# Value products of an attention taken two steps at a time, lead of four, second head's key units swapped in twos

### Which function is being tuned?

```python
def _L0_xattn_ref(query, key, value, wq, wk, wv, wo, mask):   # N=2, 16 heads of 16
    q, k, v = _proj(query, wq), _proj(key, wk), _proj(value, wv)
    scores = jnp.einsum('nhqd,nhkd->nhqk', q, k) / SCALE
    scores = jnp.where(mask, scores, -jnp.inf)
    attn = jax.nn.softmax(scores, axis=-1)
    out = jnp.einsum('nhqk,nhkd->nhqd', attn, v)
    ...
x = x + _L0_xattn_ref(_layernorm(x), ctx_1024, ctx_1024, ..., mask)
x = x + _L0_attn_ref(_layernorm(x), ...)     # small self-attention, 16 keys a group
x = x + _L0_ffn_ref(_layernorm(x), ...)      # 8 experts, top 2
```

### Which lines change?

The lead of the scores over the value products goes from five steps to four. The odd steps (second head of a pair) take their key units in the order 1, 0, 3, 2, 5, 4, 7, 6. Value products are issued at odd steps alone, those of the step before and of this one, one behind the other. The flag that ends an accumulation goes to the last two steps of a pair.

```diff
-LEAD_B = 5
+LEAD_B = 4
 LEAD_A = LEAD_B + PAIR_STEPS + 7
...
 def unit_of(step):
 
-    return step % PAIR_STEPS // 2
+    unit = step % PAIR_STEPS // 2
+    return unit ^ (step % 2)
...
                 for k in range(UT):
                     ins = pe.matmul(ps_v[32 * k:32 * k + D + 1, side * Q:(side + 1) * Q], V[:, n, u * UT + k, :],
                                     probs[:, g % PROBS, k * Q:(k + 1) * Q], start=(u == 0 and side == 0),
-                                    stop=(u == UNITS - 1), skip_group_check=True)
+                                    stop=(g % PAIR_STEPS >= PAIR_STEPS - 2), skip_group_check=True)
                 ins.then_inc(pv_done, 1)
...
-                if s >= 0:
+                if s >= 0 and s % 2 == 1:
+                    values(s - 1)
                     values(s)
```

### What does the profiler show before the change?

One profiled execution on the slowest core, in us unless ns is written; L12 is line 12 of the kernel. 1 busy time (PEld: TensorE's weight loads), 2 busy tenths in 40 slices (PEclk: granted clock), 3 DMA queues, 4 the chain that ended last, 5 costly groups with the idle time before them and its releaser, 6 DMA issues.

```text
span 730.2 us, 14850 instructions
## 1 busy us (share of the span) xinstructions
PE 678.5 (93%) x5836; PEld 447.6 (61%) x5836; DVE 501.5 (69%) x835; ACT 418.7 (57%) x754; POOL 396.8 (54%) x232
## 2 busy tenths in 40 slices
PE   5999975999999999999999999999979599999997
PEld 4898962455555555555555555555545478888887
DVE  5886655978888888888888888787032665555543
ACT  3544320057877777778777877787743344444431
POOL 5000005258887888788888888788732423333310
PEclk9999995559999999999999999999999699999999
DMA  8877849713445353535385845410002202222000
GB/s 314 298 279 251 303 135 200 99 31 58 81 58 86 57 88 50 93 51 91 54 156 131 131 92 75 71 23 2 1 1 87 87 0 88 87 86 86 0 0 30
DMA packets 29790, 71.38 MB, mean 98 GB/s; under 512 B 6433, under 2 KB 14114, under 8 KB 25506
## 3 DMA queue, kind: packets, MB, share of 16 engines
q1 hardware_dynamic: 29730, 70.55, 41.8%
HBM read 52.18 MB, written 18.35 MB: 97 GB/s over the span
## 4 chain that ended last, share of the span: by engine, by line
PE 73%; issue 9%; DVE 5%; ACT 4%; POOL 3%; SPq 2%; DMA 2%; ACTq 0%; DVEq 0%; POOLq 0%
PE ps_v L1054 19%; PE ps_a L1000 14%; PE ring L1040 9%; PE ring L1028 6%; PE ps_a L938 4%; PE ps_a L939 4%; PE ps_a L940 4%; PE ring L938 2%; PE ring L940 2%; PE ring L939 2%; PE ring L1064 2%; ACT up_high L630 2%; DVE xn L791 1%; DVE V L901 1%; SPq L354 1%
## 5 line engine op out<-in xcount | busy, mean ns | idle before, releaser
L791 DVE CUSTOM_DVE_ANT_0 xn<-ps_a,mask_bias 128x1024 bf16<-128x1024 f32 x256 | 312.2, 1224 | 76.4 <-PE ps_a L1000 76.4
L468 POOL TENSOR_TENSOR probs<-probs,mask_int 128x1024 int32<-128x1024 int32 x128 | 301.1, 2374 | 77.9 <-ACT probs L584 77.9
L584 ACT ACTIVATE probs<-ring 128x512 f32<-128x512 f32 x512 | 277.8, 596 | 76.2 <-PE ring L1040 63.0
L1054 PE MATMUL ps_v<-probs,V 128*17 128x256 f32 x2048 | 160.6, 387 | 2.2
L1000 PE MATMUL ps_a<-kst_late,qst 50*128 50x512 f32 x400 | 154.5, 474 | 5.6 <-DVE unit_max L791 3.0
L1040 PE MATMUL ring<-qst,kst_late 50*128 50x256 f32 x800 | 146.8, 303 | 0.0
L1000 PEld LDWEIGHTS ps_a<-kst_late,qst 50*128 50x128 f32 x400 | 63.2, 199 | 75.0 <-issue 49.0
L1040 PEld LDWEIGHTS ring<-qst,kst_late 50*128 50x128 f32 x800 | 106.2, 185 | 4.8 <-ACT probs L584 3.0
L938 PE MATMUL ps_a<-xnT_high,up_high 128*128 128x512 f32 x128 | 51.9, 405 | 10.7 <-DVE V L901 8.4
L1054 PEld LDWEIGHTS ps_v<-probs,V 128*17 128x17 f32 x2048 | 34.8, 95 | 37.7 <-issue 5.4
L904 DVE TENSOR_TENSOR hid_low<-V,hid_high 128x512 fp32r<-128x512 f32 x32 | 40.8, 1276 | 22.3 <-ACT hid_high L678 22.3
(11 more groups left out here) (182 smaller groups left out, 1023.7 us busy)
## 6 DMA issues: line engine op xcount, KB each, us to landing
kst_late<-k_parts SPq DMA_DIRECT2D x150, 128.0 KB, 4.6
k_parts<-kp SPq DMA_DIRECT2D x32, 512.0 KB, 4.1
ctx_raw<-ctx_in SPq DMA_DIRECT2D x16, 512.0 KB, 4.9
V<-up_w SPq DMA_DIRECT2D x8, 1024.0 KB, 4.9
kst_first<-k_parts SPq DMA_DIRECT2D x42, 128.0 KB, 4.5
V<-down_w SPq DMA_DIRECT2D x8, 512.0 KB, 3.9
qst<-q_parts SPq DMA_DIRECT2D x96, 16.0 KB, 4.2
V<-mask_k SPq DMA_DIRECT2D x1, 1024.0 KB, 9.0
```

What stands on the lines that cost most here:

```text
L468: pool.tensor_tensor(tile.bitcast(I32), tile.bitcast(I32), keep, ALU.mult).then_inc(pool_masked, 1)
L584: act.activation(probs[:, g % PROBS, c * 512:(c + 1) * 512], ring[:, TURN["scores", g, c] % RING, :], ACT.Exp).then_inc(ring_done, 1)
L791: dve.tensor_tensor_reduce(unused[:, a % 2 * 1024:(a % 2 + 1) * 1024], ps_a[:, a % 2, :], mask_bias[:, t, keys * 1024:(keys + 1) * 1024], ...
L1054: ins = pe.matmul(ps_v[32 * k:32 * k + D + 1, side * Q:(side + 1) * Q], V[:, n, u * UT + k, :], probs[:, g % PROBS, k * Q:(k + 1) * Q], st ...
```

### What were the times without the change?

| | before |
|---|---|
| median of 3 runs | 733.73 us |
| the profiled execution, its own time | 732.02 us |
| its span in the profile | 730.2 us |
| TensorE busy | 678.5 us, 93% |
| VectorE busy | 501.5 us, 69% |
| ScalarE busy | 418.7 us, 57% |
| GpSimd busy | 396.8 us, 54% |
| granted TensorE clock, 150 to 500 us | 0.98 |
| TensorE busy, 150 to 500 us | 347.73 of 350 us |
| chain that ended last, share of TensorE | 73% |

### What did the forecast say?

The prediction took TensorE to set the pace in the attention stage. Its terms summed as 733.7 - 15 + 32 + 10 + 8 = 769 us, shaded down to 764 us, range 740 to 780.

### What happened to the run time?

Slower: a run takes 7.9% more time than it did.

| | before | after |
|---|---|---|
| median of 4 runs each | 732.93 us | 794.79 us (787.18 to 795.28) |
| ratio, 95% interval | | 1.0795 (1.0741 to 1.0848) |
| profiled execution, span | 732.02 us, 730.2 us | 795.28 us, 793.5 us |
| TensorE busy | 678.5 us | 728.0 us |
| TensorE busy, 150 to 500 us | 347.73 of 350 us | 337.50 of 350 us |

The kernel became slower by 8%, about 62 us; the forecast was 764 us, 740 to 780. The numbers of the code lines are higher by one in this trace: L1029 masks, L1041 scores, L1001 scores for the maxima, L1055 value products, L585 exponential, L599 copy of the sums.

The account below looks back on a forecast made before the run.

Parts of the forecast that it names:

- The second of two adjacent value steps saves 0.12 us, 15 us in all: Attention stage, TensorE: one change from score to value products fewer per couple of steps, 0.12 us x 128 = 15 us gained.
- Where the masked step comes second, its second mask waits, 0.5 us in 64 couples: Score burst, ring of three: second mask wanted at 0.8 us, bank free about 1.2; mask block splits, 32 us added.
- Where it comes first, only the fourth bank waits, 0.16 us: Score burst of couples with the masked step first: fourth bank waits about 0.16 us in 64 couples, 10 us added.
- The end of a head pair costs 0.5 us, 8 us in all: At 16 head pairs: sums copy behind a double value block, exponentials queued, fold sooner; about 0.5 us each, 8 us added.
- The sum of 769 us, shaded to 764: Whole kernel: gain and added waits sum to 769 us, shaded to 764 since the last two terms may partly hide.
- GpSimd's masks keep enough lead with four steps: GpSimd's masks in the attention stage: a lead of four steps suffices, so nothing was added for them.
- Strongest way to the other side, 718 us if no ring wait appears: Attention stage: exponentials keep up with the burst, only the saved changeover is left, about 718 us; chance of faster 0.12.

### Why was the prediction right in its direction and wrong in its size?

The main cause, stated outright: pairing the value products puts four banks of scores in one burst against a PSUM ring of three, and TensorE waits for ScalarE to empty a bank. With the pairing undone alone the kernel took 735.4 us against 794.8; with the pairing kept and the ring grown from three to five banks it took 711.2 us against 791.1 for the same kernel with three. (These two kernels make the scores for the maxima in one PSUM bank, which frees two banks and leaves half of the keys out of the maximum.) The waits themselves cost about 34 to 36 us, net of what the pairing saves, and drops of TensorE's granted clock inside the stage, which came only with the ring of three under the pairing, another 24.

- *The second of two adjacent value steps saves 0.12 us, 15 us in all.* Right: the double block takes 0.98 to 0.99 us where two single ones took 1.11. With five banks in both kernels the whole change gained somewhat more, 21 us (732.6 to 711.2).
- *Where the masked step comes second, its second mask waits, 0.5 us in 64 couples.* Right: such a couple takes 3.19 us against 2.66 without a wait, 0.53 more. There is some luck in it: the forecast's own times, a bank free at 1.2 us and wanted at 0.8, give a wait of 0.4, and the rest comes from the split block, whose last two products take 0.33 us up to the scores, about as long as all four in one block. The delay of 0.55 us between scores and exponential, read before, is there unchanged after (304.80 to 305.35).
- *Where it comes first, only the fourth bank waits, 0.16 us.* Too small: that couple takes 2.95 us, 0.29 more. The products for the maxima did not wait with the scores; they ran ahead, and the fourth bank then ran alone for its full 0.43 us in place of 0.33, after a start about 0.2 us late. Over 64 couples that is 8 us more than forecast.
- *The end of a head pair costs 0.5 us, 8 us in all.* The wait is there, but not as an addition. ScalarE's copy does wait longer (0.63 us against 0.21), and TensorE's products stand idle for 0.64 us ahead of the fold. But the fold then stands where the next second mask would have waited: that mask block lasts 0.34 us there. The couples alone give 64 x (0.53 + 0.29) - 15 = 37 us, which is already the 34 to 36 us of the pairs.
- *The sum of 769 us, shaded to 764.* At the full clock the unshaded sum would have been met, 733 + 36 = 769, by luck: 8 us too little for the fourth bank and 8 too much for the ends of the pairs cancel.
- *The step that failed* is one that the text took without saying so: every term was priced at a granted clock of 1.00, that of the stage before, and a change of the clock was put at nothing. After, the stage has 11 short drops to 1.2 GHz and one of about 27 us near its end. A head pair with a drop takes 27.3 to 27.7 us in place of 26.22, and the last one, in the long drop, 31.6 against 19.0 before. Together the drops cost about 24 us inside the stage, and they put the result above the range of 740 to 780.
- *GpSimd's masks keep enough lead with four steps.* Right but for the last pair: with the lead of four and the new order but no pairing the kernel took 735.4 us, half a per cent above the kernel before. In the last pair of that kernel, where TensorE has no scores for the maxima to make, it waits 1.5 us for a mask of GpSimd, and the pair takes 21.35 us in place of 18.98. In the changed kernel no value product waits for GpSimd.
- *Strongest way to the other side, 718 us if no ring wait appears.* Its condition was false with three banks. With five it was true, and the kernel took 711.2 us, so the mechanism of the gain was sound.

What made the clock fall inside the stage is settled as far as the ring: the same double blocks of value products with five banks show no window below 1.00 from 170 to 510 us. The page "TensorE: Matmul & The Clock Gate" of the Trainium skill, section "A second HAM failure mode: psum-queue depth-cycling", describes such a case: when TensorE cycles through PSUM banks and idles for short moments between groups of products, its clock swings between the two levels and the throughput falls though single products look normal. The traces agree in that the drops came with three banks under a burst of four and went with five. It stays open which of the waits brings the drops. With repeated products in the waits of the couples the short drops went from 11 to 8 and to 6, one profile each, and the kernel stayed at 794.0 and 795.3 us, as the added products cost about what they gave. Those kernels kept the 0.64 us in which TensorE's products stand idle ahead of the fold at the end of a pair, and in every kernel with drops each of them starts just behind this place, 2.6 to 3.7 us after the start of the copy of sums. So the idle time at the end of a pair may be the cause, and no run tested it alone; as two drops stand close to a whole number of pairs apart, their distance alone may also keep them in this place.

### What carries over to other kernels?

Before putting two blocks of a round of work side by side, count how many buffers the rest then asks for in one burst, and how long the consumer keeps each: here 0.55 us until it starts and 0.6 us for a bank, so a fourth bank out of three was due at 1.0 us and free at 1.2. If the new order makes TensorE wait regularly, price the lower clock as well; the drops cost about 24 us beside some 35 for the waits. Before filling waits to hold the clock up, look where the drops start and fill the wait ahead of that place too, which no run here did. A change that loses for want of a buffer may win with one more: with five banks the same pairing made the kernel 3% faster. That kernel got its two banks by leaving half of the keys out of the maximum, so it shows what the banks are worth and is not itself a replacement.

### What did the runs show of the hardware?

The granted clock dropped to its lower level, 1.2 GHz, again and again in a stretch where TensorE's products never stood idle for longer than 0.64 us at a time and were busy for 25.21 of 26.22 us in a pair: eleven times for about 3.4 us in the changed kernel between 210 and 542 us of the span, and not once between 170 and 530 us in the kernel before. Each drop started 1.4 to 2.4 us after the end of such an idle stretch of 0.64 us, which comes once in a pair.

A product that can run beside another one, on other rows of the array, is lost as cover when its partner waits. The products for the maxima went ahead while the fourth bank of scores was held, and the scores then took 0.43 us alone in place of 0.33, so a wait that by ScalarE's rate should have cost 0.16 us cost 0.29. The two products of a held mask bank took 0.33 us behind their wait, about what all four took in one block.
